# ScalarE evicts both halves of the values' banks, VectorE only counts

## The chip, the cores and the metric

The kernel runs on one core of a Trainium2 chip. The metric is the device time of one execution in microseconds; below 5836.42 us is the median of three runs of the kernel before. One more execution was recorded by the hardware profiler, and all rows shown come from that one.

## The reference

The layer normalises an image over groups of 8 channels, forms queries, keys and values by 1x1 convolutions, lets each 8x8 block of pixels attend to the 14x14 window around it (8 heads of 32 channels, with relative position terms), and adds the result to the input:

```python
q = einsum('bchw,oc->bohw', gn(x), q_weight)       # blocks of 8x8 queries
kv = pad(einsum('bchw,oc->bohw', gn(x), kv_weight), 3)   # windows of 14x14 keys and values
attn = softmax(einsum('bnqd,bnkd->bnqk', q, k) * SCALE + pos_embed_rel(q, height_rel, width_rel))
out = x + einsum('bnqk,bnkd->bnqd', attn, v)       # x: (8, 256, 96, 96) float32
```

## The kernel before

An image is 12 rows of blocks, and there are 8 images, so the loop body (unrolled over t = 0 to 11, looped over images) handles 96 rows of blocks. One row t is 13 steps s = 0 to 12. In every step TensorE computes the scores of one key tile (`scores`, L694 and L701), ScalarE takes the exponential of both head groups (`expo`, L859), and TensorE multiplies the result with the values `vt` and with ones (`weigh`, L719) into a bank of sums and denominators. Between these stand two kinds of other work, written out by hand in the order in which every engine meets them:

- The maxima for the next row: TensorE multiplies into one of two banks `mxb` (L680), VectorE reduces it (L1015). Unit n of TensorE waits until VectorE has reduced unit n-2. Units 18 and 19 stand in step 0, 20 and 21 in step 1, 22 and 23 in step 2; units 0 to 17 of the row after stand in steps 6 to 12, of which the third of a step (5, 8, 11) stands behind the step's projections.
- Projections, one after the other in two alternating banks `proj`. The plan of a row lists them by step: Q queries, K keys, V values, B position terms, N a transpose of the maxima, W the values of the upper edge (in the first and the last row only). A task of number p may write its bank when both counters `proj_hi` and `proj_lo` have reached p-1, that is when task p-2 has been evicted. ScalarE evicts each projection and raises `proj_hi`; for Q, K and B VectorE then reads the bank too, computes a remainder against what ScalarE wrote, and raises `proj_lo`.

The values of a row of blocks are evicted in four pieces: three with two pairs of tiles each in steps 4, 8 and 12 (V with j = 0, 1, 2; 12 matmuls on L611 fill one bank), and a fourth of half a bank in step 0 of the next row (j = 3, ScalarE alone on L842). In the three full pieces, partitions 0 to 63 of the bank hold the even tiles and 64 to 127 the odd ones. ScalarE copies the even half (L838) and VectorE the odd half (L992), both released by TensorE's last matmul, side by side. There are 318 such evictions: 6 ahead of the loop, 3 in each of 96 rows, and 3 more of the edge in each of the 8 last rows.

VectorE has one more duty, a window: for each pair of blocks it takes the reciprocal of the denominators (L1021) and multiplies (L1025). Windows 0 to 4 of a row stand at the head of steps 3, 5, 7, 9 and 11, window 5 at the end of step 12. In rows t = 0 to 7 it also computes moments of the next image in steps 4, 8 and 12, behind the step's tasks (L947).

SyncE's queue stores queries, keys and position terms to memory and loads them back in another layout, in a fixed order: behind the keys of step 11 (`k_mem`, then `ks`) come the queries of the next row (`qs`, L289), which the first B task of that row (L629 in step 2) waits for.

Around step 12 VectorE's order is: maxima 16 and 17, V, moments (t up to 7), window 5; then in step 0 maxima 18 and 19.

Of the kernel before, what the change touches and what calls it, by code (L numbers as in the profile page):

```python
# [7 lines left out]
ACT = mybir.ActivationFunctionType  # L8
# [3 lines left out]
P = 128  # L12
# [117 lines left out]
def build(nc, x, wq, wk, wv, relr, masks_c, keyhot_c, bhot_c, ident_c, mean8_c, out):  # L130
    ctx = ExitStack()
    with ctx:
        def sb(name, shape, dt):
            return ctx.enter_context(nc.sbuf_tensor(name, shape, dt))
# [10 lines left out]
        vt = sb("vt", [P, TILES, CH], F32)  # L145
# [74 lines left out]
        proj_hi = sem("proj_hi")  # L220
        proj_lo = sem("proj_lo")
# [574 lines left out]
        @block.scalar  # L796
        def _(act):
            act.sem_inc(exp_done, HEAD)
            act.wait_ge(w_scaled, 1)
            nc.scalar.activation(w_hl[:, :, 0, :, :].rearrange("p w h c -> p w (h c)"), wraw, ACT.Copy)\  # L800
                .then_inc(w_hi, 1)
            nc.scalar.activation(r_hl[:].rearrange("p k c -> p (k c)"), rraw, ACT.Copy).then_inc(w_hi, 1)
            def task(t, item, p, k, sems):
                kind, rest = item[0], item[1:]
                bank = proj[k % 2]
                act.wait_ge(proj_done, p + 1)
                if kind == "Q":
                    g, part = rest[1:]
                    if part == 0 and sems["q"] is not None:
                        act.wait_ge(stored_b, sems["q"][g])  # L810
                    for j in COLS:
                        ins = nc.scalar.activation(spread(qnat[:, g, 0], part, *j), gather(bank, *j), ACT.Copy)
                    ins.then_inc(proj_hi, 1)
                elif kind == "K":
                    g, half = rest[1:]
                    if half == 0 and sems["k"][g] is not None:
                        act.wait_ge(stored_k, sems["k"][g])
                    nc.scalar.activation(knat[:, 0, KPARTS[half][0]:KPARTS[half][1]],
                                         bank[:, 0:KPARTS[half][1] - KPARTS[half][0]], ACT.Copy)\
                        .then_inc(proj_hi, 1)  # L820
                elif kind == "Z":
                    if sems["z"][rest[0]] is not None:
                        act.wait_ge(stored_z, sems["z"][rest[0]])
                    nc.scalar.activation(edge_rows(knatz[:, 0]),
                                         bank[:, 0:HALO * PITCH].rearrange("p (m q) -> p m q", m=TILES), ACT.Copy)\
                        .then_inc(proj_hi, 1)
                elif kind == "G":
                    if rest[0] == 1:
                        act.wait_ge(proj_lo, p + 1)
                        nc.scalar.activation(stat[:, 5, :], stat[:, 4, :], ACT.Sqrt).then_inc(rooted, 1)  # L830
                    if not isinstance(p, int) or p:
                        act.wait_ge(proj_hi, p)
                    act.sem_inc(proj_hi, 1)
                elif kind in ("V", "W"):
                    u = (t + rest[0]) % NB if kind == "V" else EDGE
                    to, j = 64 * (u % 2), rest[1]
                    if j < 3:
                        nc.scalar.activation(vt[to:to + 64, 4 * j:4 * j + 4:2, :],  # L838
                                             bank[0:64, :].rearrange("p (m c) -> p m c", m=2), ACT.Copy)\
                            .then_inc(proj_hi, 1)  # L840
                    else:
                        nc.scalar.activation(vt[to:to + 64, NB, :], bank[64:P, 0:CH], ACT.Copy).then_inc(proj_hi, 1)  # L842
                elif kind == "B":
                    g, odd = rest[1:]
                    which = 2 * ((t + rest[0]) % 2) + odd
                    nc.scalar.activation(parity(qnat[:, g, 0], odd),  # L846
                                         bank[:, 0:6 * NQ].rearrange("p (m q) -> p m q", q=NQ), ACT.Identity,
                                         bias=masks[:, which:which + 1]).then_inc(proj_hi, 1)
                else:
                    if sems["s"] is not None:  # L850
                        act.wait_ge(moved_s, sems["s"])
                    nc.scalar.activation(nmt[:, rest[1], :], bank[0:24, 0:P], ACT.Copy, scale=1.0 / SHIFT)\
                        .then_inc(proj_hi, 1)

            def expo(m, g, number):
                act.wait_ge(st_done, number + 2)
                halves = tiles_of(m)
                r0, n = halves[0][0], len(halves)
                nc.scalar.activation(prob[:, g, :, r0:r0 + n, :],  # L859
                                     stb[g][:].rearrange("p (h r q) -> p h r q", h=GH, r=2)[:, :, r0:r0 + n, :],  # L860
                                     ACT.Exp).then_inc(exp_done, 1)

            act.wait_ge(zeros_set, ZEROS)
            act.wait_ge(w_lo, 2)
            for k, item in enumerate(PRO):
                again = {"q": (16, 32) if item[:2] == ("Q", 1) else None, "z": (None, 16), "s": None,
                         "k": (32, 48) if item[:2] == ("K", 1) else (None, 16)}
                task(0, item, k, k, again)

            with act.Fori(0, IMGS) as b:  # L870
                p0 = act.snap(b * TASKS)
                s0 = act.snap(b * (NB * STEPS))
                n0 = act.snap(b * (32 * NB))
                z0 = act.snap(b * 32)
                h0 = act.snap(b * (2 * NB * MS))
                for t in range(NB):
                    for s in range(TILES):
                        for g in range(GROUPS):
                            expo(s, g, s0 + (STEPS * t + 2 * s + g))
                        for item in PLANS[t][s]:  # L880
                            task(t, item, p0 + at(t, item), at(t, item),
                                 {"q": (n0 + 16 * (2 * t + 3), n0 + 16 * (2 * t + 4)),
                                  "k": (n0 + 16 * (2 * t + 4), n0 + 16 * (2 * t + 5)), "z": (z0 + 32, z0 + 48), "s": h0 + 2 * t * MS if item == ("N", 0, 1) and t else
                                  h0 + (2 * t + 1) * MS if item == ("N", 1, 0) else None})

        @block.vector
        def _(dve):
# [64 lines left out]
            def task(t, item, p, k, g0):  # L952
                kind, rest = item[0], item[1:]
                bank = proj[k % 2]
# [28 lines left out]
                elif kind == "Z":  # L983
                    g = rest[0]
                    nc.vector.tensor_tensor(edge_rows(knatz[:, 1]),
                                            bank[:, 0:HALO * PITCH].rearrange("p (m q) -> p m q", m=TILES),
                                            edge_rows(knatz[:, 0]), ALU.subtract).then_inc(proj_lo, 1)
                elif kind in ("V", "W"):
                    u = (t + rest[0]) % NB if kind == "V" else EDGE
                    to, j = 64 * (u % 2), rest[1]  # L990
                    if j < 3:
                        nc.vector.tensor_copy(vt[to:to + 64, 4 * j + 1:4 * j + 4:2, :],  # L992
                                              bank[64:P, :].rearrange("p (m c) -> p m c", m=2)).then_inc(proj_lo, 1)
                    else:
                        dve.wait_ge(proj_hi, p + 1)
                        dve.wait_ge(proj_lo, p)
                        dve.sem_inc(proj_lo, 1)
                elif kind == "B":
                    g, odd = rest[1:]
                    which = 2 * ((t + rest[0]) % 2) + odd  # L1000
                    nc.vector.scalar_tensor_tensor(out=parity(qnat[:, g, 1], odd),  # L1001
                                                   in0=bank[:, 0:6 * NQ].rearrange("p (m q) -> p m q", q=NQ),
                                                   scalar=masks[:, which:which + 1], in1=parity(qnat[:, g, 0], odd),
                                                   op0=ALU.add, op1=ALU.subtract).then_inc(proj_lo, 1)
                elif kind == "N":
                    dve.wait_ge(proj_hi, p + 1)
                    dve.wait_ge(proj_lo, p)
                    dve.sem_inc(proj_lo, 1)
# [143 lines left out]
```

## Time and profile before

| what | value |
|---|---|
| median of 3 runs | 5836.42 us (5823.7 to 5857.12) |
| profiled execution, whole time | 5848.15 us |
| profiled execution, span | 5846.6 us |
| mean granted TensorE clock, share of full speed | 0.964 |
| TensorE busy | 4964.3 us, 85% |
| VectorE busy | 3721.5 us, 64% |
| ScalarE busy | 2260.0 us, 39% |
| GpSimd busy | 2347.0 us, 40% |
| VectorE's values copies (L992) | 220.7 us in 318 |
| ScalarE's values copies (L838) | 188.1 us in 318 |

The span is from the first to the last instruction; the whole time holds 1.55 us more around it. Busy shares are means over the whole span and say nothing of where an engine is waited for; that is read from the chain of waits and from the waits by pair of engines.

### The profile page before, as it was taken

To read this page: it belongs to the slowest core of one execution; us is meant where nothing else is said; L and a number is where in the kernel's file an instruction comes from. 1 tells how busy PE (TensorE), PEld (TensorE's weight loads), DVE (VectorE), ACT (ScalarE), POOL (GpSimd) and SP (SyncE) were. 2 spreads that over 40 slices of the span, in tenths; PEclk is the share of its full clock that TensorE was granted. 3 is DMA by queue.
4 is the path that set the end of the run, shared out by engine and by line. 5 is a ranking of instruction groups with operands and counts; after the bars stand their busy time and mean duration, and the time that the engine had idled before them with its cause. 6 is when DMAs were issued, how large, how long until landed. Compare 5 with 4: busy or idle time off the path is not lost.

```text
span 5846.6 us, 297388 instructions
## 1 busy us (share of the span) xinstructions
PE 4964.3 (85%) x125621; PEld 3481.8 (60%) x125621; DVE 3721.5 (64%) x6530; ACT 2260.0 (39%) x4730; POOL 2347.0 (40%) x2822
## 2 busy tenths in 40 slices
PE   3888888888888888888888888888888888888887
PEld 2665665656655666666566665666666666665555
DVE  3666656666666666666666666666666666666665
ACT  1433443334333343333433443433433333343333
POOL 4334343443334343434334343434343434344433
PEclk8999999999999999999999999999999999999999
DMA  6555455554555544555445555555454555455544
GB/s 206 158 151 172 132 162 153 164 156 143 159 155 165 149 152 143 169 154 162 144 150 167 159 158 152 157 149 169 147 165 139 171 155 157 142 165 158 168 136 149
DMA packets 438431, 915.04 MB, mean 157 GB/s; under 512 B 72538, under 2 KB 282402, under 8 KB 436802
## 3 DMA queue, kind: packets, MB, share of 16 engines
q1 hardware_dynamic: 336610, 587.43, 34.3%
q0 software_dynamic: 100448, 307.89, 17.2%
q8 instruction: 1034, 16.94, 1.2%
q14 instruction: 339, 2.78, 0.2%
HBM read 573.87 MB, written 321.20 MB: 153 GB/s over the span
## 4 chain that ended last, share of the span: by engine, by line
PE 49%; DVE 15%; issue 13%; DMA 13%; SPq 4%; POOL 3%; ACT 2%; DVEq 1%; POOLq 0%; ACTq 0%
PE pvb L719 12%; DVE rr L1021 8%; PE stb L701 6%; PE proj L611 6%; PE mxb L680 6%; PE proj L599 5%; PE proj L629 5%; PE proj L581 4%; DMA k_mem<-knat 4%; PE stb L694 4%; DVE nm L1015 3%; DMA bl<-b_mem 3%; DMA qs<-q_mem 3%; DVE bst L947 2%; SPq L315 2%
## 5 line engine op out<-in xcount | busy, mean ns | idle before, releaser
L859 ACT ACTIVATE prob<-stb 128x512 f32<-128x512 f32 (+1 forms) x2496 | 1277.5, 562 | 2019.4 <-PE stb L701 2019.2
L1015 DVE TENSOR_REDUCE nm<-mxb 128x2 f32<-128x448 f32 x2322 | 1348.2, 617 | 618.1 <-PE mxb L680 617.1
L532 POOL TENSOR_TENSOR ostage<-osc,ostage 128x256 f32<-128x256 f32 x576 | 419.2, 731 | 1980.6 <-DVE osc L1025 1977.8
L719 PE MATMUL pvb<-prob,vt 128*32 128x64 f32 (+1 forms) x27648 | 1107.4, 245 | 80.0 <-issue 79.7
L719 PE MATMUL pvb<-prob,ones 128*32 128x64 f32 (+1 forms) x27648 | 1083.0, 240 | 78.1 <-issue 77.9
L1021 DVE RECIPROCAL rr<-pvb 128x256 f32<-128x256 f32 x576 | 1008.2, 1750 | 166.9 <-PE pvb L719 163.3
L680 PE MATMUL mxb<-ks,qs 128*64 128x256 f16 x9288 | 788.9, 282 | 343.3 <-DVE nm L1015 259.1
L719 PEld LDWEIGHTS pvb<-prob,vt 128*32 128x32 f32 x27648 | 702.4, 113 | 276.9 <-issue 255.3
L701 PE MATMUL stb<-qs,ks 128*64 128x128 f16 (+1 forms) x19968 | 790.8, 222 | 58.5 <-issue 58.2
L719 PEld LDWEIGHTS pvb<-prob,ones 128*32 128x32 f32 x27648 | 748.1, 112 | 88.7 <-issue 87.5
L701 PEld LDWEIGHTS stb<-qs,ks 128*64 128x64 f16 x19968 | 586.7, 112 | 338.6 <-issue 316.1
L680 PEld LDWEIGHTS mxb<-ks,qs 128*64 128x64 f16 x9288 | 422.9, 112 | 493.3 <-DVE nm L1015 381.6
L629 PE MATMUL proj<-qs,r_hl 96*32 96x48 f16 x24832 | 464.8, 228 | 155.9 <-issue 79.7
L611 PE MATMUL proj<-w_hl,xs 128*128 128x256 f16 x4440 | 564.7, 277 | 5.3 <-issue 5.1
L599 PE MATMUL proj<-xs,w_hl 128*128 128x448 f16 (+2 forms) x2460 | 538.1, 359 | 21.5 <-POOLq L470 16.7
L694 PE MATMUL stb<-bl,bhot 33*64 33x512 f16 (+1 forms) x4992 | 504.0, 391 | 61.2 <-issue 47.2
L629 PEld LDWEIGHTS proj<-qs,r_hl 96*32 96x32 f16 x24832 | 356.8, 103 | 311.6 <-issue 237.9
L581 PE MATMUL proj<-xs,w_hl 128*128 128x104 f16 (+2 forms) x4116 | 503.6, 272 | 11.9 <-issue 8.3
L611 PEld LDWEIGHTS proj<-w_hl,xs 128*128 128x128 f16 x4440 | 407.2, 99 | 123.6 <-issue 68.3
L1001 DVE SCALAR_TENSOR_TENSOR qnat<-proj,masks,qnat 128x384 f16<-128x384 f32 x388 | 239.4, 617 | 377.7 <-ACT qnat L846 370.4
L462 POOL TENSOR_SCALAR xs<-xn 128x832 f16<-128x832 f32 (+1 forms) x216 | 471.8, 2184 | 18.9
L475 POOL DMA_DIRECT2D ostage<-in_x x392 | 215.4, 550 | 616.5 <-DMA out_x<-ostage 583.5
(63 smaller groups left out, 4288.3 us busy)
## 6 DMA issues: line engine op xcount, KB each, us to landing
ks<-k_mem SPq DMA_DIRECT2D x588, 208.0 KB, 3.6
qs<-q_mem SPq DMA_DIRECT2D x582, 192.0 KB, 4.9
k_mem<-knat SPq DMA_DIRECT2D x196, 416.0 KB, 3.3
ostage<-in_x POOLq DMA_DIRECT2D x392, 192.0 KB
q_mem<-qnat SPq DMA_DIRECT2D x196, 384.0 KB, 2.7
b_mem<-qnat SPq DMA_DIRECT2D x194, 384.0 KB, 4.0
schunk<-in_x POOLq DMA_DIRECT2D x384, 192.0 KB
out_x<-ostage POOLq DMA_DIRECT2D x384, 192.0 KB, 5.2
```

The lines of the kernel that those rows point to most:

```text
L462: nc.gpsimd.tensor_scalar(hi, padded, 1.0, None, ALU.mult).then_inc(pool_step, 1)
L581: mm = nc.tensor.matmul(o[:, :, c:c + c1], w_hl[:, 0, ws, h, P * g:P * g + P], xs[:, xslot(u), ms, h, :, c0 % NQ:c0 % NQ + c1], start=(n = ...
L599: mm = nc.tensor.matmul(bank[:, 0:cols], w_hl[:, 1, ws, h, P * g:P * g + P], px, start=(n == 0), stop=(n == 5))
L611: mm = nc.tensor.matmul(bank[:, CH * i:CH * i + CH], px, w_hl[:, 2, ws, h, :], start=(n == 0), stop=(n == 5))
L629: mm = nc.tensor.matmul(o, r_hl[:, which, :], q, start=(cls == 0), stop=(cls == 2 * BLOCK - 1), skip_group_check=True)
L680: mm = nc.tensor.matmul(o, qs[:, t % 2, h, NQ * m:NQ * m + NQ], tiles, start=True, stop=True, skip_group_check=True)
L694: nc.tensor.matmul(o[g][64 * half:64 * half + 64], bhot[64 * g:64 * g + DH + 1, m % 2, 64 * half:64 * half + 64], bl[64 * g:64 * g + DH + ...
L701: mm = nc.tensor.matmul(o[g][64 * half:64 * half + 64, h].rearrange("p r q -> p (r q)"), ks[:, GH * g + h, slot, NQ * m:NQ * m + NQ], qs[: ...
L719: mm = nc.tensor.matmul(o, v, prob[:, g, h].rearrange("p r q -> p (r q)")[:, c0:c0 + n], start=(blk == m and m % 2 == 0 and g == 0 and kin ...
L859: nc.scalar.activation(prob[:, g, :, r0:r0 + n, :], stb[g][:].rearrange("p (h r q) -> p h r q", h=GH, r=2)[:, :, r0:r0 + n, :], ACT.Exp).t ...
L1015: nc.vector.tensor_reduce(nm[:, m // 6, 2 * g:2 * g + 2, m % 6], windows, axis=AX.XY, op=ALU.max, negate=True).then_inc(max_done, 1)
L1021: nc.vector.reciprocal(rr[:], bank[:, 256:512]).then_inc(dve_step, 1)
```

## The change

For a full bank of values (j = 0, 1, 2) ScalarE now issues two copies, partitions 0 to 63 to the even tiles and then 64 to 127 to the odd ones, and the second raises `proj_hi`. VectorE copies nothing: as it did before for the fourth piece alone, it waits until `proj_hi` and `proj_done` show that the task is evicted, then raises `proj_lo`, so that the count stays in step.

```diff
                     if j < 3:
-                        nc.scalar.activation(vt[to:to + 64, 4 * j:4 * j + 4:2, :],
-                                             bank[0:64, :].rearrange("p (m c) -> p m c", m=2), ACT.Copy)\
-                            .then_inc(proj_hi, 1)
+                        for i in range(2):
+                            ins = nc.scalar.activation(vt[to:to + 64, 4 * j + i:4 * j + 4:2, :],
+                                                       bank[64 * i:64 * i + 64, :].rearrange("p (m c) -> p m c", m=2),
+                                                       ACT.Copy)
+                        ins.then_inc(proj_hi, 1)
...
-                    if j < 3:
-                        nc.vector.tensor_copy(vt[to:to + 64, 4 * j + 1:4 * j + 4:2, :],
-                                              bank[64:P, :].rearrange("p (m c) -> p m c", m=2)).then_inc(proj_lo, 1)
-                    else:
-                        dve.wait_ge(proj_hi, p + 1)
-                        dve.wait_ge(proj_lo, p)
-                        dve.sem_inc(proj_lo, 1)
+                    dve.wait_ge(proj_hi, p + 1)
+                    dve.wait_ge(proj_lo, p)
+                    dve.sem_inc(proj_lo, 1)
```

The two engines' rows move as follows (TensorE's are the same in both kernels). VectorE at step 12 of a row with moments, before: maxima 16 and 17, the copy of the values, the moments, window 5.

```order
L1013 REGISTER_ALU
L1015 TENSOR_REDUCE nm<-mxb 128x2 [waits mx_done]
L958 REGISTER_ALU
L992 COPY vt<-proj 64x2x256 [waits proj_done]
L945 REGISTER_ALU
L947 BN_STATS bst<-schunk 128x6 [waits chunk_in]
L947 BN_STATS bst<-schunk 128x6
L1019 REGISTER_ALU
L1021 RECIPROCAL rr<-pvb 128x256 [waits pv_done]
```

The same place now (lines behind the change have other numbers: L1013 here is the maximum, L1019 the reciprocal):

```order
L1011 REGISTER_ALU
L1013 TENSOR_REDUCE nm<-mxb 128x2 [waits mx_done]
L960 REGISTER_ALU
L947 REGISTER_ALU [waits proj_lo,proj_done,proj_hi]
L949 BN_STATS bst<-schunk 128x6 [waits chunk_in]
L949 BN_STATS bst<-schunk 128x6
L1017 REGISTER_ALU
L1019 RECIPROCAL rr<-pvb 128x256 [waits pv_done]
```

The copy is gone, and what stood behind it stands behind a wait for `proj_hi`, which only ScalarE raises. ScalarE at step 8, before: the two exponentials, the values, the two copies of a Q task.

```order
L859 ACTIVATE prob<-stb 128x512 [waits st_done]
L806 REGISTER_ALU
L838 ACTIVATE vt<-proj 64x2x256 [waits proj_done]
L806 REGISTER_ALU
L812 ACTIVATE qnat<-proj 128x12x4x5 [waits stored_b,proj_done]
L812 ACTIVATE qnat<-proj 128x12x4x3
```

The same place now:

```order
L861 ACTIVATE prob<-stb 128x512 [waits st_done]
L806 REGISTER_ALU
L839 ACTIVATE vt<-proj 64x2x256 [waits proj_done]
L839 ACTIVATE vt<-proj 64x2x256
L806 REGISTER_ALU
L812 ACTIVATE qnat<-proj 128x12x4x5 [waits stored_b,proj_done]
L812 ACTIVATE qnat<-proj 128x12x4x3
```

A second copy stands between the first and the Q task, without a wait of its own.

## Rows read from the trace of the kernel before

**Rows 1.** The page: busy time, the chain that ended last.

```profile
PE 4964.3 (85%) x125621; PEld 3481.8 (60%) x125621; DVE 3721.5 (64%) x6530; ACT 2260.0 (39%) x4730; POOL 2347.0 (40%) x2822
...
PE 49%; DVE 15%; issue 13%; DMA 13%; SPq 4%; POOL 3%; ACT 2%; DVEq 1%; POOLq 0%; ACTq 0%
```

**Rows 2.** Groups by line: shapes xcount | busy us, mean ns | idle before, releaser.

```profile
L859 ACT ACTIVATE prob<-stb 128x512 f32<-128x512 f32 x2112 | 1150.3, 594 | 1874.3 <-PE stb L701 1874.1
L838 ACT ACTIVATE vt<-proj 64x512 f32<-64x512 f32 x318 | 188.1, 592 | 316.1 <-PE proj L611 316.1
```

**Rows 3.** Waits by pair: us in total, times, longest us.

```profile
DVE vt L992 <- PE proj L611: 315.7, 316, 3.8
PE mxb L680 <- DVE nm L1015: 259.1, 244, 4.1
PE proj L629 <- DMA qs<-q_mem: 37.0, 37, 3.2
```

**Rows 4.** Timeline, step 12 to step 1: start us, us, instruction xcount [idle <-releaser].

```profile
1623.86 0.59 ACT L838 ACTIVATE vt<-proj 64x512 f32<-64x512 f32 x1 [1.32 <-PE proj L611]
1623.86 0.69 DVE L992 COPY vt<-proj 64x512 f32<-64x512 f32 x1 [0.47 <-PE proj L611]
...
1624.58 1.02 DVE L947 BATCH_NORM_STATS2 bst<-schunk 128x6 f32<-128x384 f32 x2
...
1624.92 0.66 ACT L859 ACTIVATE prob<-stb 128x256 f32<-128x256 f32 x2 [0.48 <-PE stb L701]
...
1625.64 1.76 DVE L1021 RECIPROCAL rr<-pvb 128x256 f32<-128x256 f32 x1
...
1627.52 1.09 ACT L859 ACTIVATE prob<-stb 128x512 f32<-128x512 f32 x2 [0.90 <-PE stb L701]
1627.84 2.28 DVE L1015 TENSOR_REDUCE nm<-mxb 128x2 f32<-128x448 f32 x4
...
1628.51 0.94 PE L680 MATMUL mxb<-ks,qs 128*64 128x256 f16 x8 [0.81 <-DVE nm L1015]
```

**Rows 5.** Timeline, step 12 to step 1 of a row without moments.

```profile
1504.33 0.69 DVE L992 COPY vt<-proj 64x512 f32<-64x512 f32 x1 [0.47 <-PE proj L611]
...
1505.06 1.76 DVE L1021 RECIPROCAL rr<-pvb 128x256 f32<-128x256 f32 x1
...
1508.46 0.14 PEld L680 LDWEIGHTS mxb<-ks,qs 128*64 128x64 f16 x4 [0.33 <-DVE nm L1015]
```

**Rows 6.** The chain that ended last, same step 12: start us, us, what.

```profile
1623.86 0.05 DVE vt L992
...
1627.75 0.02 DVEq L996
...
1627.82 0.05 DVEq L997
```

**Rows 7.** Timeline, step 8 behind the values, and step 9.

```profile
1607.26 0.69 DVE L992 COPY vt<-proj 64x512 f32<-64x512 f32 x1 [0.47 <-PE proj L611]
1608.33 0.66 ACT L812 ACTIVATE qnat<-proj 128x240 f16<-128x240 f32 x2 [0.48 <-PE proj L581]
1609.01 0.68 DVE L974 TENSOR_TENSOR qnat<-proj,qnat 128x240 f16<-128x240 f32 x2 [1.06 <-ACT qnat L812]
...
1613.87 0.41 PE L680 MATMUL mxb<-ks,qs 128*64 128x256 f16 x4 [1.70 <-DVE nm L1015]
```

**Rows 8.** Timeline of TensorE, the first long idle behind step 1, four rows.

```profile
328.59 0.63 PE L629 MATMUL proj<-qs,r_hl 96*32 96x48 f16 x20 [2.75 <-issue]
...
1514.38 1.13 PE L629 MATMUL proj<-qs,r_hl 96*32 96x48 f16 x64 [1.92 <-DMA qs<-q_mem]
...
1697.59 0.22 PE L719 MATMUL pvb<-prob,vt 128*32 128x64 f32 x1 [1.11 <-issue]
...
3891.80 0.74 PE L629 MATMUL proj<-qs,r_hl 96*32 96x48 f16 x24 [2.75 <-issue]
```

**Rows 9.** The page's DMA queues: packets, MB, share.

```profile
q8 instruction: 1034, 16.94, 1.2%
```

## The prediction

> **What bounds the kernel now.** I read the page first. TensorE is busy 85% of the span, and the chain that ended last runs over TensorE for 49%, over VectorE for 15%, over "issue" (an engine waits and the profile names no one) for 13% and over DMA for another 13% [rows 1]. So TensorE's order of work sets the pace, and a change on two other engines counts where TensorE waits for them. The next view is the waits by pair of engines. TensorE waits 244 times for VectorE's maxima, 259.1 us in all [rows 3], and nothing else in the program makes it wait for VectorE as long. So the question is whether the values' eviction stands ahead of one of those maxima.
>
> The third view is the timeline around step 12. TensorE's last values matmul releases both copies at 1623.86. VectorE's next instruction, the moments, starts at 1624.58, its reciprocal at 1625.64, its maxima 18 to 21 at 1627.84, and TensorE, which wants to write unit 20, has then been idle 0.81 us for them [rows 4]. VectorE has no gap from the copy to the maxima, and the chain that ended last goes through the copy [rows 6]. In step 8 the same copy leads to a Q task: the copy ends at 1607.95 and VectorE then waits 1.06 us for ScalarE's part of Q [rows 7].
>
> **What the change removes and adds.** It removes 318 copies of 0.69 us on VectorE. In 316 of them VectorE had been waiting for TensorE [rows 3], so it always comes early; what it gives up is not a queue that it was late in, and its place is taken by a wait for ScalarE. It adds 318 copies on ScalarE of the same shape as the one there, 592 ns [rows 2]. Two instructions of ScalarE without a wait between them overlap: a pair of exponentials takes 1.09 us [rows 4] where one takes 594 ns [rows 2], so 0.10 us less than twice one. The pair of copies should then end 2 x 0.59 - 0.10 = 1.08 us after its start.
>
> **Step 12, where the wait is on the path.** Today VectorE's next instruction starts 1624.58 - 1623.86 = 0.72 us after the release, and 1505.06 - 1504.33 = 0.73 us in a row without moments [rows 4, 5]. From now on it starts after the pair (1.08), the hand-over from ScalarE to VectorE (0.02: a Q copy pair ends at 1608.33 + 0.66 = 1608.99 and VectorE's remainder starts at 1609.01 [rows 7]) and VectorE's own wait and count. Those two instructions are in the chain of step 0, where the fourth piece is counted in the same way: from 1627.75 to 1627.87, 0.12 us [rows 6]. Sum 1.22, so VectorE is 1.22 - 0.73 = 0.49 us later, which I round to 0.5. From below it is 0.37, if the wait's own instructions cost nothing (1.10 - 0.73); from above 0.59, if the two copies do not overlap (1.18 + 0.02 + 0.12 - 0.73). I take 0.5, the value that every row above points to.
>
> What is queued behind the waiting instruction is moments (in 64 of 96 rows), window 5 and maxima 18 to 21, and TensorE waits for maximum 18 at unit 20. It waits there already, 0.81 us in the row shown [rows 4]; in the 32 rows without moments it still waits 0.33 us at unit 21, for maximum 19 [rows 5]. So TensorE is 0.5 us late in step 1 of each of 96 rows: 48 us (36 to 57).
>
> **What swallows it.** The delay is lost if TensorE next stands still for something that does not depend on step 12 of VectorE. There are two such things. The first task B in step 2 waits for the queries' load, whose place in SyncE's queue is behind the keys of step 11: 37 waits, 37.0 us, 1.0 us each [rows 3], such as the 1.92 us at 1514.38 [rows 8]. Nearly all are longer than 0.5, so 37 rows of blocks lose nothing. The second is TensorE's idle time of kind "issue". Its instructions arrive over queue 8 in 1034 pieces [rows 9], which is 251242 / 1034 = 243 instructions or 122 matmuls with their weights each [rows 1]. I take it that a piece is asked for when TensorE goes over into the one ahead of it. A wait for a piece within 122 matmuls behind unit 20 then swallows the delay, since it had been asked for before; one further behind is asked for later by as much. Of the first kind I count 7 among the rows of blocks without a q_mem wait, the first at 328.59, the last at 3891.80; the 1.11 us at 1697.59 is of the second kind [rows 8]. That leaves 96 - 37 - 7 = 52 rows with 0.5 us each: 26 us.
>
> A rule of the Trainium skill bears on this ("Runtime: NRT & Kernel Launch", Instruction fetch mechanics): the sequencer fetches the next 16 KiB block while it executes the current one, and crossing a block is mostly hidden. The trace differs here, with 2.75 us of idle time in the middle of a task that waits for no one [rows 8]. By the rule nothing would be swallowed by fetching, and the sum would be 59 x 0.5, about 30 us; by the row it is 26.
>
> **Steps 4 and 8, and the edge.** VectorE waits there for ScalarE's next copy anyway: in step 8 that came 1.06 us behind the end of its own, so 1.75 us after the release [rows 7], and the new wait ends at 1.22. This cover is 0.5 us wide. ScalarE itself has 0.48 us of idle time between the values and its next instruction in step 8, and again at step 12 before the exponential [rows 4, 7]; a pair ends 0.49 us later than a single copy. So its next instruction is late by 0.01 us at most if the copies overlap, and by 0.11 if they do not. At step 8 this would reach TensorE, since the Q task leads to the third maximum of step 9, where TensorE idles 1.70 us for VectorE [rows 7]: 96 x 0.01 = 1 us, at most 96 x 0.11 = 11. Step 4 and step 12 are worth nothing here: step 4's copy is not ahead of a wait of TensorE, and step 12's exponential has the next step's matmuls as cover. The banks come free 0.5 us later, but a bank is written again only two tasks on, at least a task of 12 matmuls away. The 24 evictions of the edge and the 6 ahead of the loop stand among these and add no places of their own.
>
> **Sum.** 26 + 1 = 27 us. Against the profiled execution (5846.6 of span and 1.55 around it, 5848.15) that is 5875. The median of the runs, 5836.42, is 11.7 lower; the prediction is for it: 5863. The forecast's own range is 52 x 0.37 = 19, or 12 if some 20 more rows are swallowed, to 52 x 0.59 + 11 = 42: 12 to 42 us, 5848 to 5878.
>
> **Rivals.**
>
> Nothing is swallowed. If the q_mem waits shrink only on paper (the load is late too, because SyncE's order is pushed back with everything else) and fetches follow TensorE, each of 96 rows pays in full: 48 us, with the upper bounds 57 + 11 = 68. Time 5884 to 5904. For it: every part of a row hangs on the part before it, the store and the load of the queries too. Against it: the queries' load hangs on the keys of step 11, which is ahead of the delay.
>
> Everything is swallowed. TensorE idles for "issue" in many places further down the row as well, 13% of the chain [rows 1]. If pieces are fetched further ahead than I take it, a later stop gives the 0.5 us back. Time 5836 to 5846. Against it: the stops that I can see come at one piece's distance.
>
> Faster. VectorE is freed of 220 us, and in step 8 it leads into Q, maximum 8, window 3 and the maximum for which TensorE idles 1.70 us. If VectorE came to the values late, it would save a copy (0.69 less 0.12, 0.57 us) each time: 96 x 0.57 = 55 us, 5781. The point from which this decides is an arrival over 1.10 us after the release. Against it: it arrives before the release in 316 of 318.
>
> **How the numbers follow.** What a measurement of this kernel can tell from no change is about 0.5%, 29 us here. The forecast has a chance of 0.55, nothing swallowed 0.20, everything swallowed 0.18, faster 0.07. The forecast's middle lies just inside 29 us: I give 0.33 of its 0.55 to the same and 0.22 to slower. Slower is then 0.22 + 0.20 = 0.42, the same 0.33 + 0.18 = 0.51, faster 0.07. The range leaves out the faster case and the top of the dear one: 5832, a few us under no change since the three runs spread by 33 us, to 5897.
>
> **What would show it.** ScalarE's copies come in 636, a pair in 1.08 us; if 1.18, the upper bounds hold. VectorE's reciprocal or moments behind step 12 start 1.2 us after the release in place of 0.73. TensorE's idle time for VectorE at unit 20 grows from 0.81 to 1.3 us, so the sum over TensorE's waits for maxima (259.1 us) grows by some 48; the wait for q_mem shrinks from 37.0 us by about half. Step 8's remainder still starts 1.75 us after the release. I am wrong if VectorE's next instruction at step 12 is not late, or if the time at unit 20 grows and the whole does not, or by far more.

## The result: 1.6% slower, and more from step 8 than from step 12

The changed kernel takes 5932.73 us (median of four runs) against 5837.82 us: a ratio of 1.0156, 95% interval 1.0117 to 1.0195, some 91 to 95 us. The page of its profiled execution (first the span, then busy time and share by engine):

```profile
span 5934.9 us, 298024 instructions
PE 5034.9 (85%) x125621; PEld 3522.1 (59%) x125621; DVE 3497.3 (59%) x6212; ACT 2449.3 (41%) x5048; POOL 2342.2 (39%) x2822
```

VectorE has lost its copies (224 us less busy) and ScalarE has got them (189 us more), as the diff says. What nobody touched is TensorE: the same 125621 matmuls are busy 70.6 us longer [rows 1]. The span has grown by 88.3 us. So only some 18 us more is time in which no matmul runs, and the rest is matmuls that take longer.

The waits by pair of engines (us in total, times, longest us), to be held against [rows 3]:

```profile
PEld mxb L680 <- DVE nm L1013: 447.5, 455, 4.3
PE mxb L680 <- DVE nm L1013: 318.3, 256, 4.1
DVE bst L949 <- ACT vt L839: 120.4, 64, 1.9
DVE rr L1019 <- ACT vt L839: 45.1, 24, 1.9
PE proj L629 <- DMA qs<-q_mem: 19.7, 19, 2.5
```

VectorE now waits for ScalarE's copies, in 64 rows with moments and 24 without. TensorE waits 59 us longer for the maxima, and the wait for the queries' load has halved. The timeline around step 12 of one row (start us, us, instruction, in brackets idle time and who ended it), the place of [rows 4]:

```profile
1775.23 1.19 ACT L839 ACTIVATE vt<-proj 64x512 f32<-64x512 f32 x2 [1.32 <-PE proj L611]
...
1776.64 1.02 DVE L949 BATCH_NORM_STATS2 bst<-schunk 128x6 f32<-128x384 f32 x2 [1.88 <-ACT vt L839]
...
1777.58 1.74 DVE L1019 RECIPROCAL rr<-pvb 128x256 f32<-128x256 f32 x1
...
1780.43 0.94 PE L680 MATMUL mxb<-ks,qs 128*64 128x256 f16 x8 [1.35 <-DVE nm L1013]
```

The pair takes 1.19 us and not 1.08, VectorE goes on 1776.64 - 1775.23 = 1.41 us after TensorE's release, where it was 0.72 [rows 4], and TensorE's idle time at unit 20 is 1.35 us, where it was 0.81. Step 8 of the same stretch, the place of [rows 7]:

```profile
1757.08 1.19 ACT L839 ACTIVATE vt<-proj 64x512 f32<-64x512 f32 x2 [0.99 <-PE proj L611]
...
1758.30 0.67 ACT L812 ACTIVATE qnat<-proj 128x240 f16<-128x240 f32 x2
1758.99 0.69 DVE L976 TENSOR_TENSOR qnat<-proj,qnat 128x240 f16<-128x240 f32 x2 [2.39 <-ACT qnat L812]
...
1763.84 0.41 PE L680 MATMUL mxb<-ks,qs 128*64 128x256 f16 x4 [1.85 <-DVE nm L1013]
```

ScalarE's Q copy starts 1.22 us after the release (1.07 before), VectorE's remainder 1.91 us after it (1.75 before), and TensorE idles 1.85 us in step 9 (1.70 before). It is 0.15 us all along the chain. What it does to TensorE is seen when the stretch is cut into step 9 and step 10. Of the changed kernel (columns: stretch, its length; busy us and number of instructions of TensorE, its weight loads, VectorE, ScalarE and GpSimd; granted clock as a share of 2.4 GHz; busy share and GB/s of DMA):

```profile
1759.41:1765.20 5.79, 3.94 (x77) 2.38 (x70) 5.75 (x12) 1.72 (x4) 1.83 (x3) 0.99 0.24 71
1765.20:1769.23 4.03, 4.03 (x98) 2.83 (x95) 1.33 (x3) 1.35 (x3) 0.00 (x0) 0.59 0.27 102
```

And the same two steps of the same row in the kernel before:

```profile
1728.25:1733.88 5.63, 3.93 (x79) 2.38 (x72) 5.60 (x12) 1.72 (x4) 1.83 (x3) 1.00 0.24 73
1733.88:1736.46 2.58, 2.58 (x97) 1.94 (x93) 1.34 (x3) 1.22 (x3) 0.00 (x0) 1.00 0.39 152
```

Step 9 is 0.16 us longer, which is the wait. Step 10, which waits for nothing, is 1.45 us longer: TensorE's clock fell to its lower level, 1.2 GHz, behind the idle time of step 9 (granted clock 0.59 of full speed over step 10, where it was 1.00). In the next row of the changed kernel step 9 is as long and the clock does not fall, and step 10 takes 2.58 us.

Over the whole trace I summed, by step, the time of the step (from its first score matmul to that of the next), the time in it in which TensorE runs neither a matmul nor a weight load, and the time at the lower clock in stretches that begin in it, over all 96 rows (us; the last line's idle time is counted from TensorE's first instruction to its last):

| step | before: time, idle, low clock | after: time, idle, low clock |
|---|---|---|
| 1 | 312.2, 55.4, 0.0 | 390.3, 105.7, 99.0 |
| 2 | 646.3, 172.2, 92.2 | 600.4, 115.4, 61.4 |
| 9 | 523.5, 143.1, 6.8 | 548.2, 156.5, 81.9 |
| 10 | 264.2, 1.6, 23.9 | 286.0, 0.4, 27.3 |
| all and the rest | 5846.6, 810.8, 428.3 | 5934.9, 826.4, 560.5 |

Step 1 pays 78 us and step 2 gives 46 back; steps 9 and 10 pay 46 and nothing gives it back. The lower clock falls 24 times in step 9, once before. Idle time is up by 16 us, time at the lower clock by 132. At half speed 132 us do the work of 66, close to the 70.6 us by which TensorE's matmuls are busy longer.

The falls go with the length of the wait. In the 64 rows of blocks with moments TensorE's longest idle time in step 9 was 1.68 to 1.70 us before, and the clock fell behind it in 7 rows, each time early in step 10. It is 1.83 to 1.86 us now, and the clock falls behind it in 31 rows, in 23 of them still in step 9 and in 8 early in step 10. In the 32 rows without moments the idle time is 0.76 to 1.15 us in both kernels; the one fall in step 9 before and the 24th now lie there, in a row t = 8.

### The profile page after: what moved, and what is told of

It is laid out like the page before. It is cut to its first block, busy times and chain, and to the rows that moved or that the text cites. A ratio compares the mean times of both kernels' runs of the same rounds, so it can differ in the third digit from the quotient of the medians.

```text
span 5934.9 us, 298024 instructions
## 1 busy us (share of the span) xinstructions
PE 5034.9 (85%) x125621; PEld 3522.1 (59%) x125621; DVE 3497.3 (59%) x6212; ACT 2449.3 (41%) x5048; POOL 2342.2 (39%) x2822
## 4 chain that ended last, share of the span: by engine, by line
PE 49%; DVE 14%; issue 13%; DMA 11%; POOL 4%; ACT 4%; SPq 4%; DVEq 1%; POOLq 0%; ACTq 0%
PE pvb L719 12%; DVE rr L1019 7%; PE stb L701 7%; PE mxb L680 7%; PE proj L611 6%; PE proj L599 5%; PE proj L629 4%; PE stb L694 4%; DMA k_mem<-knat 4%; DMA bl<-b_mem 3%; DVE nm L1013 3%; PE proj L581 3%; DVE bst L949 2%; ACT vt L839 2%; SPq L315 2%
## 5 line engine op out<-in xcount | busy, mean ns | idle before, releaser
L1013 DVE TENSOR_REDUCE nm<-mxb 128x2 f32<-128x448 f32 x2322 | 1347.6, 616 | 726.9 <-PE mxb L680 714.6
L719 PE MATMUL pvb<-prob,vt 128*32 128x64 f32 (+1 forms) x27648 | 1119.5, 247 | 59.1 <-issue 58.8
L680 PE MATMUL mxb<-ks,qs 128*64 128x256 f16 x9288 | 803.0, 285 | 414.4 <-DVE nm L1013 318.3
L719 PE MATMUL pvb<-prob,ones 128*32 128x64 f32 (+1 forms) x27648 | 1099.7, 243 | 60.2 <-issue 59.8
L1019 DVE RECIPROCAL rr<-pvb 128x256 f32<-128x256 f32 x576 | 1006.7, 1748 | 194.5 <-PE pvb L719 123.5
L701 PE MATMUL stb<-qs,ks 128*64 128x128 f16 (+1 forms) x19968 | 807.5, 225 | 54.5 <-issue 54.3
L701 PEld LDWEIGHTS stb<-qs,ks 128*64 128x64 f16 x19968 | 600.6, 114 | 344.7 <-issue 322.1
L839 ACT ACTIVATE vt<-proj 64x512 f32<-64x512 f32 x636 | 376.3, 592 | 303.1 <-PE proj L611 296.6
L976 DVE TENSOR_TENSOR qnat<-proj,qnat 128x240 f16<-128x240 f32 (+1 forms) x784 | 268.1, 384 | 386.0 <-ACT qnat L812 385.6
```

What stands on the lines that cost most here:

```text
L680: mm = nc.tensor.matmul(o, qs[:, t % 2, h, NQ * m:NQ * m + NQ], tiles, start=True, stop=True, skip_group_check=True)
L701: mm = nc.tensor.matmul(o[g][64 * half:64 * half + 64, h].rearrange("p r q -> p (r q)"), ks[:, GH * g + h, slot, NQ * m:NQ * m + NQ], qs[: ...
L719: mm = nc.tensor.matmul(o, v, prob[:, g, h].rearrange("p r q -> p (r q)")[:, c0:c0 + n], start=(blk == m and m % 2 == 0 and g == 0 and kin ...
L839: ins = nc.scalar.activation(vt[to:to + 64, 4 * j + i:4 * j + 4:2, :], bank[64 * i:64 * i + 64, :].rearrange("p (m c) -> p m c", m=2), ACT ...
L1013: nc.vector.tensor_reduce(nm[:, m // 6, 2 * g:2 * g + 2, m % 6], windows, axis=AX.XY, op=ALU.max, negate=True).then_inc(max_done, 1)
L1019: nc.vector.reciprocal(rr[:], bank[:, 256:512]).then_inc(dve_step, 1)
```

## Experiments

Every ratio is to the kernel before on the same chip, with its 95% interval.

**Theory A**: VectorE's lateness at steps 8 and 12 lengthens TensorE's waits for maxima, and most of the cost is TensorE's clock falling behind them. **Theory B**: ScalarE's queue is longer by 318 copies, and each place costs alike; the clock is a by-product.

**Which step.** Three kernels, each with the change in one step alone (j = 2 is step 12, 1 is step 8, 0 is step 4):

```diff
-                        nc.scalar.activation(vt[to:to + 64, 4 * j:4 * j + 4:2, :], ...)
+                        for i in range(2 if j in BOTH else 1):
+                            ins = nc.scalar.activation(vt[to:to + 64, 4 * j + i:4 * j + 4:2, :], ...)
...
-                    if j < 3:
+                    if j < 3 and j not in BOTH:
                         nc.vector.tensor_copy(vt[to:to + 64, 4 * j + 1:4 * j + 4:2, :], ...)
```

Step 12 alone:

> ScalarE takes both halves in step 12 alone; steps 4 and 8 are as before. Theory A (late maxima and a fallen TensorE clock): the wait behind step 12 is 0.68 us later in each of 96 rows, TensorE's idle time in step 1 rises by about 50 us and most of it is swallowed in step 2, but TensorE's clock falls in step 1 as it does after the change (about 99 us at half clock that were not there). Steps 0 to 8 of the trace after are together 39 us longer than before, so about +40 us over before (5878), step 9 as before. Theory B (ScalarE's queue is longer, each of the three places costs alike): a third of 95, about +32 us, and no more in step 1 than elsewhere.

Measured 1.0040 (1.0015 to 1.0065), some 23 us, less than the 40 of theory A. Step 1 is 71 us longer, 53 of it idle, and step 2 is 56 us shorter, all of it idle time; 55 us of low clock begin in step 1 that were not there. The wait for the queries' load, 37.0 us before [rows 3], is almost gone:

```profile
PE proj L630 <- DMA qs<-q_mem: 9.8, 22, 1.7
```

Step 8 alone:

> ScalarE takes both halves in step 8 alone. Theory A: ScalarE's Q copy starts 0.13 us later, VectorE's remainder, maximum 8 and window 3 with it, TensorE's idle time in step 9 rises by about 13 us and its clock falls there (75 us more at half clock in step 9): steps 9 and 10 of the trace after are 46 us longer than before, so about +46 us over before (5884) with steps 1 and 2 as before. Theory B: about +32 us.

Measured 1.0118 (1.0091 to 1.0145), some 69 us: three quarters of the whole change, from the one step to which the prediction had given 1 us, and more than the 46 of theory A. Steps 9 and 10 are together 45 us longer, as in the changed kernel, and 89 us of low clock begin in step 9. The remaining 26 us of that profiled execution lie elsewhere (steps 2, 3 and 6 are 43 us longer, step 5 is 19 us shorter), in part as idle time and in part as low clock; I have no further account of those.

Step 4 alone:

> ScalarE takes both halves in step 4 alone. Theory A: no maximum of VectorE hangs on it, so within 10 us of before (5828 to 5848). Theory B: about +32 us (5870).

Measured 0.9995 (0.9976 to 1.0015). The three add up, 0.40 + 1.18 - 0.05 = 1.53% against 1.56%, and theory B, by which they would be alike, falls. That does not yet show the clock's part in theory A.

**Is it the pair's length?** The prediction took 1.08 us for it, since ScalarE's other pairs overlap by 0.10. In the pair the second copy reads other partitions (64 to 127). So, in step 8 alone, let it read the first ones again:

```diff
-                                                       bank[64 * i:64 * i + 64, :].rearrange("p (m c) -> p m c", m=2),
+                                                       bank[0:64, :].rearrange("p (m c) -> p m c", m=2),
```

> As the run with both halves on ScalarE in step 8 alone, but ScalarE's second copy reads partitions 0 to 63 again in place of 64 to 127 (the odd tiles of step 8 hold the even ones' values; the time is what is looked at). It asks why the pair took 1.19 us and not 1.09. If two copies from the same partitions overlap as ScalarE's other pairs do, ScalarE's Q copy starts on time and theory A expects the whole cost of step 8 to go, 5840 to 5860, with the half clock of step 9 at about 7 us. If they do not overlap, the change of partitions is not the reason, and the run repeats the 1.2% of that one (5905 to 5920).

Measured 0.9980 (0.9958 to 1.0003): the whole cost of step 8 is gone. Its timeline in step 8:

```profile
1710.28 1.07 ACT L840 ACTIVATE vt<-proj 64x512 f32<-64x512 f32 x2 [0.99 <-PE proj L612]
1711.38 0.66 ACT L813 ACTIVATE qnat<-proj 128x240 f16<-128x240 f32 x2
1712.07 0.68 DVE L977 TENSOR_TENSOR qnat<-proj,qnat 128x240 f16<-128x240 f32 x2 [2.25 <-ACT qnat L813]
```

The same in the kernel with step 8 changed and the right partitions:

```profile
1742.70 1.19 ACT L840 ACTIVATE vt<-proj 64x512 f32<-64x512 f32 x2 [0.99 <-PE proj L612]
1743.92 0.66 ACT L813 ACTIVATE qnat<-proj 128x240 f16<-128x240 f32 x2
1744.61 0.69 DVE L977 TENSOR_TENSOR qnat<-proj,qnat 128x240 f16<-128x240 f32 x2 [2.38 <-ACT qnat L813]
```

The pair takes 1.07 us in all 104 such places of the one kernel and 1.19 to 1.20 in all 104 of the other. The two kernels differ in the partitions that this copy reads and in nothing else, and it is worth 1.4% of the time. The Q copy starts 1.10 us after the release in the one, 0.03 later than before the change, and 1.22 in the other. VectorE does the same in both: it has no copy and only passes the count, so the freed VectorE and its new wait are worth nothing in step 8.

The Trainium skill ("Perfetto Trace Analysis", Optimizing Scalar/DVE Operations) says of an instruction's overhead for data access that about twice as much of it shows in the profiled latency, as the half in which writes are acknowledged overlaps with the next instruction. An overlap of that kind is seen here where both copies read the same partitions (1.07 us, 0.11 less than twice 0.59), and none where they do not (1.19).

**Is it the clock?** Matmuls whose result nobody reads, put where TensorE waits for a maximum, into the bank of the next task:

```diff
+            def fill(p, k):
+                bank = bank_of(p, k)
+                for _ in range(5):
+                    nc.tensor.matmul(bank[:, 0:512], w_hl[:, 0, 0, 0, 0:P],
+                                     w_hl[:, 2, 0].rearrange("p h c -> p (h c)"), start=True, stop=True,
+                                     skip_group_check=True)
...
+                        if s != 1 and s in FILL:
+                            nxt = PLANS[t][s + 1][0]
+                            fill(p0 + at(t, nxt), at(t, nxt))
```

First the changed kernel with them in steps 1 and 9:

> The changed kernel with five more matmuls of 512 columns, whose results nobody reads, in steps 1 and 9 of every row, where TensorE waits for VectorE's maxima; nothing else differs. They take about 1.1 us of the 1.1 us (step 1) and 1.6 us (step 9) that TensorE idles there. Theory A: the half clock of steps 1 and 9 (99 and 82 us of it after the change) goes almost wholly, and the kernel is 40 to 70 us faster than the changed one (5865 to 5895). Theory B, or if the clock were only a by-product: no faster than the changed kernel, or slower by the extra work, 5930 to 5990.

Measured 1.0039 (1.0017 to 1.0060), 5872 us: 1.2 of the 1.56% are gone, with more work on TensorE and VectorE and ScalarE as late as ever. No low clock begins in steps 1 and 9; steps 9 and 10 are together 1 us longer than before the change, where they were 46 (the filling also takes away the low clock that step 10 had before the change, so this is not yet the clock's part). Step 1 stays 76 us longer than before, as without filling.

Then step 8 alone with five in step 9, and the kernel before with the same five, which is what the filling itself costs:

> ScalarE takes both halves in step 8 alone (1.2% slower than before), with five matmuls of 512 columns that nobody reads in step 9, where TensorE waits for VectorE. VectorE is as late as without them. Theory A (the lateness of 0.14 us costs what it does because TensorE's clock falls behind it): half clock begun in step 9 goes from 89 us to under 10, steps 9 and 10, 45 us longer together than before, come back to within 10 us of it, and the whole to 0.998 to 1.006 of before. If the clock is only a by-product of a longer wait, the ratio stays at 1.010 or above.

> The kernel before with the five matmuls of 512 columns in step 9: what the filling itself costs. Theory A: the clock has little to win in step 9 here (7 us of half clock, 24 in step 10), so 1.000 to 1.006, and ScalarE's step 8 under the same filling (1.0064) is then within 0.4% of it, where without filling the two were 1.2% apart. If the clock were not what makes step 8 dear, the distance would stay at 1.2%, and this kernel would be at 0.995.

Measured 1.0064 (1.0043 to 1.0085) and 1.0034 (1.0017 to 1.0051). The first is a little over the range that I gave for it. Filling costs 0.3% by itself: TensorE's idle time falls by 96 us in step 9 and rises by 46 us in steps 2, 3 and 7, 22 of them without a named releaser; how the filling causes that is not shown. Under the same filling ScalarE's step 8 costs 0.3% (some 0.0 to 0.6, by the two intervals), without it 1.2%. In steps 9 and 10 the same comparison gives 14 us with filling (7 us over before in the one, 7 under in the other) and 45 without. So of those 45 us some 14 are the lateness itself (96 x 0.15) and some 31 the clock. Steps 9 and 10 of one row, step 8 alone, without filling:

```profile
1804.14:1809.93 5.79, 3.94 (x83) 2.70 (x78) 5.76 (x12) 1.72 (x4) 1.83 (x3) 1.00 0.22 68
1809.93:1813.97 4.04, 4.04 (x97) 2.84 (x94) 1.34 (x3) 1.35 (x3) 0.00 (x0) 0.58 0.28 103
```

and with it:

```profile
1804.09:1809.86 5.77, 5.02 (x88) 3.14 (x82) 5.74 (x12) 1.72 (x4) 1.83 (x3) 1.00 0.21 68
1809.86:1812.44 2.58, 2.58 (x97) 1.95 (x93) 1.35 (x3) 1.22 (x3) 0.00 (x0) 1.00 0.44 161
```

Step 9 is as long, since VectorE is as late; TensorE is busy 5.02 us of it in place of 3.94, the clock holds, and step 10 is back at 2.58 us. The control, as many matmuls of 16 columns:

> ScalarE takes both halves in step 8 alone, and in step 9 stand as many matmuls that nobody reads as in the run before last (five), but of 16 columns each: the same instructions to fetch, hardly any work. If the work keeps the clock up (theory A), these do not: half clock in step 9 stays near 89 us, steps 9 and 10 stay 30 to 45 us longer than before, and the ratio is 1.010 to 1.018. If it was the shifted instructions that moved the time, this kernel is at the 1.0064 of that run.

Measured 1.0092 (1.0061 to 1.0124), with 31 us of low clock begun in step 9, where I had expected some 89, and steps 9 and 10 together 28 us longer. It lies between the two, under the ranges given. The control is not clean: these matmuls too break up TensorE's idle time, whose longest piece in the 64 rows with moments is 1.72 to 1.75 us, where it was 1.83 to 1.86 without them, and the clock falls in step 9 or early in step 10 in 17 of those rows, where it fell in 27. The intervals of this run and of the filled one overlap, so by the whole time alone the two are not apart; by steps 9 and 10 (28 us against 7) they are.

Step 12 alone with five in step 1:

> ScalarE takes both halves in step 12 alone (1.004 of before), with five such matmuls in step 1, where TensorE waits for maxima 18 and 19. Theory A: the 55 us of half clock begun in step 1 go, worth up to 27 us, of which step 2 takes back a part as it did with the wait itself: 0.996 to 1.003. If the clock were not what costs, 1.004 or above by the filled matmuls.

Measured 1.0052 (1.0032 to 1.0073), no gain, which by what I had written speaks against theory A at step 12. The low clock of step 1 is gone, but step 1 is no shorter than without filling (78 us over before, 71 without), and TensorE still idles 20 us there. The trace shows two halves. In the 64 rows behind a step 12 with moments step 1 takes 4.22 us on average in place of 4.43, some 14 us in all. In the other 32 it takes 3.75 in place of 3.12, some 20 us: TensorE idled only 0.43 us there, and the five matmuls are 1.08 us of work (5.02 - 3.94 in the rows above). So the clock in step 1 is worth some 14 us in that execution; what of it would reach the whole stays open.

The kernel before with two matmuls in step 1, three in step 7 and six in step 9:

> The kernel before with matmuls of 512 columns that nobody reads where TensorE waits for VectorE's maxima: 2 in step 1, 3 in step 7, 6 in step 9 of every row. Theory A: half clock follows such waits in the kernel before too (65 us of it in step 7, 31 in steps 9 and 10); it should fall there, and the kernel gain up to half of that, 0 to 50 us (5795 to 5845). If the filled matmuls of the changed kernel helped in another way (by shifting the points at which TensorE waits for instructions), no gain here or a loss of up to 1%.

Measured 1.0025 (1.0006 to 1.0044), and low clock down by 123 us. Half of that, which I had hoped for, did not come: steps 3 and 4 together lost 56 us, 45 of it idle. That is the outcome that I had given to the rival, by which filling moves the points where TensorE waits for instructions; the control with the same filling in both kernels is what answers it for step 8. In these runs added work paid in the changed kernel, with its many falls behind step 9's wait, and not in the kernel before.

**A better version.** At step 12 ScalarE may take both halves if nothing of VectorE stands behind the pair. VectorE's count moves behind the moments and window 5 (`late`: the last values task of step 12, the edge's in the last row of blocks), and steps 4 and 8 stay as before the change:

```diff
                         for item in PLANS[t][s]:
+                            if late(item, s, t):
+                                continue
                             task(t, item, p0 + at(t, item), at(t, item), g0)
...
                     window(w, w0 + (WINDOWS * t + w), s0 + (STEPS * t + STEPS), d0 + (WINDOWS * t + w))
+                    for item in PLANS[t][TILES - 1]:
+                        if late(item, TILES - 1, t):
+                            task(t, item, p0 + at(t, item), at(t, item), g0)
```

> ScalarE takes both halves in step 12 alone, and VectorE raises its count for them only behind the moments and window 5, so that nothing of VectorE stands behind ScalarE's pair. Theory A: moments and reciprocal start up to 1.1 us earlier than in the kernel before, TensorE's 55 us of idle time in step 1 go to under 20, but as with the run on step 12 alone most of what step 1 wins or loses comes back in step 2, where queries and instructions are waited for: 5820 to 5845. If ScalarE's second copy itself were what costs at step 12, it would stay at the 1.004 of that run (about 5868).

Measured 0.9922 (0.9897 to 0.9947), 5812 us: faster than both kernels, and by more than I had expected. Its timeline at step 12:

```profile
1734.90 1.01 DVE L950 BATCH_NORM_STATS2 bst<-schunk 128x6 f32<-128x384 f32 x2
1735.46 1.19 ACT L840 ACTIVATE vt<-proj 64x512 f32<-64x512 f32 x2 [1.32 <-PE proj L612]
1736.08 1.76 DVE L1027 RECIPROCAL rr<-pvb 128x256 f32<-128x256 f32 x1 [0.16 <-PE pvb L720]
```

The moments now start ahead of the release, and the reciprocal 0.62 us after it in place of 1.78. TensorE's waits for maxima are shorter than before by 45 us, and the wait for the queries' load takes part of that back:

```profile
PE mxb L681 <- DVE nm L1021: 213.9, 175, 3.9
PE proj L630 <- DMA qs<-q_mem: 83.1, 58, 4.6
```

Step 1 is 67 us shorter and step 2 is 41 us longer. The same with filling in steps 7 and 9:

> The two together: ScalarE takes both halves of step 12 with VectorE's late count, and filled matmuls in steps 7 (3) and 9 (6); none in step 1, where TensorE should not wait any more. If both gains stand, they add: 5775 to 5835.

Measured 0.9935 (0.9906 to 0.9964): the filling adds nothing.

## Why the prediction was wrong, step by step

- **The pair of copies: 1.08 us, measured 1.19.** The overlap of 0.10 was read from pairs that read the same partitions and carried over to one that does not. The prediction gave 1.18 as its upper case and did not follow where it leads. Even its upper bounds, 42 us in all, are less than half of the 95 measured.
- **Step 8: 1 us, at most 11; measured 69.** This is the term that failed. The 0.11 us of lateness was seen, and that it reaches TensorE in step 9; measured, the chain is 0.15 us late and TensorE's idle time in step 9 is 13.4 us longer, near the upper case. It was priced as waiting time alone. The wait in step 9 was already 1.70 us, and being 0.15 us longer it is followed by the lower clock in 31 of the 64 rows with moments in place of 7; the fall shown above costs 1.45 us in step 10. Without the lateness the cost is gone (same partitions, 0.998); with the lateness and a busy TensorE it is down to some quarter (0.3%, 0.0 to 0.6). Of the 69 us, 45 are found in steps 9 and 10, some 14 as waiting and some 31 as low clock; the other 24 stay without an account.
- **"VectorE's remainder still starts 1.75 us after the release"**: it starts at 1.91, released by ScalarE.
- **Step 12: 0.5 us, measured 0.69** (1.41 - 0.72). 0.11 of the difference is the pair, 0.08 the hand-over and count, 0.22 in place of 0.14. In 96 rows it would be 66 us; TensorE's idle time in step 1 rose by 50, against 48 forecast.
- **What swallows it: 44 of 96 rows, 22 us; measured nearly all.** Idle time in step 2 fell by 57 us, in the run with step 12 alone by 55. The wait for the queries' load shrank by half, as forecast. Most of the rest came from idle time of kind "issue", 144 us of step 2 before and 106 now: the rule that a delay is lost only inside the piece already asked for was too narrow. A piece is also not the 243 instructions of the prediction: in the kernel before, 138 of the 221 distances between such idle times over 0.8 us are exact multiples of 256 of TensorE's instructions, its sequencer's included. By the Trainium skill's rule ("Runtime: NRT & Kernel Launch", Instruction fetch mechanics), which lets a new block cost little, there would have been less to swallow; the traces differ from it with up to 2.75 us of such waits. Net, step 12 costs 23 us, and 26 were forecast. That the two are close is luck: more was late and more was swallowed than forecast, and low clock of step 1, worth some 14 us, came in that the prediction did not have.
- **Step 4: nothing.** Measured 0.9995.
- **The rivals.** None of the three is what happened. "Nothing is swallowed" comes nearest in time (5884 to 5904) and is wrong in its reason. What was missing was a rival for TensorE's clock. Its mean stood in the table of the kernel before (0.964, that is 428 us at the lower clock), but [rows 1 to 9] do not show where it falls, as no row of a clock was asked for by stretch.

## What to carry to other kernels

Where one engine waits for another once per turn, look at the granted clock of the stretch behind the wait before pricing a few tenths of a microsecond more: here 13 us more of waiting in step 9 went with 45 us in steps 9 and 10 and 69 in the whole. Two instructions that overlap on an engine need not overlap when the second works on other partitions, as ScalarE's copies show; take the time of a pair from a pair of the same kind. And when work moves to another engine, let the engine that only passes a count on pass it behind the work that does not need it.

## What the runs showed of the hardware

- Two ScalarE copies of 64x512 from one PSUM bank, one behind the other: 1.07 us when both read partitions 0 to 63, 1.19 to 1.20 when the second reads 64 to 127, in each of 104 places.
- TensorE fell to its lower clock in step 9 or early in step 10, behind an idle time of 1.83 to 1.86 us, in 31 of 64 rows of the changed kernel and in 27 of 64 with step 8 alone changed; behind one of 1.72 to 1.75 us in 17 of 64 (the control of 16 columns); and behind one of 1.68 to 1.70 us in 7 of 64 (the kernel before). A step of 2.58 us then took 4.03. The Trainium skill ("Perfetto Trace Analysis", Matmul Optimizations) says that the engine scales its power with use, so that matmuls should run back to back. The traces agree: five matmuls of 512 columns in the gap, whose results nobody reads, held the clock through steps 9 and 10 of all 96 rows in each of the three runs that have them.
- Five matmuls with their weight loads more in every row of blocks, put where TensorE waits anyway, cost the kernel before 0.3%.
